# Attention heads of a graph network: two tiles in two-part fp16 instead of one, three rectified rows prepared five steps ahead, loads and joint in another order

**Profiler page.** How to read it: one execution, slowest core, us unless ns; L and a number is a source line. 1 busy time by engine, 2 the same in 40 slices (tenths; PEclk the granted TensorE clock), 3 DMA queues, 4 the chain that set the end, 5 groups by cost and what they waited for, 6 DMA issues and landing times.

```text
span 959.6 us, 16169 instructions
## 1 busy us (share of the span) xinstructions
PE 914.2 (95%) x6129; PEld 617.9 (64%) x6129; DVE 702.4 (73%) x1399; ACT 445.5 (46%) x445; POOL 40.2 (4%) x52
## 2 busy tenths in 40 slices
PE   5999999999999889999999999998998999999994
PEld 2444454444455589999999999994545665565541
DVE  5798975217556678999899988967696576776774
ACT  3672450110111278988988988975422212112110
POOL 0010000000000000000100100000000000000000
PEclk9999989999999879999999999999999999999996
DMA  9879020014220263434434333211000011121110
GB/s 356 346 165 344 32 86 2 0 34 156 67 78 29 70 183 96 81 103 103 88 87 102 82 100 63 58 29 58 0 1 1 31 41 42 40 80 40 43 50 17
DMA packets 23228, 81.14 MB, mean 85 GB/s; under 512 B 2611, under 2 KB 4019, under 8 KB 23182
## 3 DMA queue, kind: packets, MB, share of 16 engines
q1 hardware_dynamic: 19150, 61.00, 18.0%
q0 software_dynamic: 4032, 19.52, 10.4%
HBM read 57.08 MB, written 3.91 MB: 64 GB/s over the span
## 4 chain that ended last, share of the span: by engine, by line
PE 76%; DVE 10%; issue 5%; ACT 4%; DMA 3%; SPq 1%; ACTq 0%; POOL 0%; DVEq 0%
PE ps L1512 21%; PE ps L1460 17%; PE ps L1612 15%; PE ps L1629 9%; PE ps L1450 3%; DMA r_s<-in_adjT_dram 3%; PE ps L1659 2%; PE ps L1441 2%; PE ps L1432 1%; PE ps L1760 1%; DVE r_st L1173 1%; ACT r_st L679 1%; DVE bns L956 1%; PE ps L1682 1%; PE ps L1477 1%
## 5 line engine op out<-in xcount | busy, mean ns | idle before, releaser
L1612 PE MATMUL ps<-r_s,r_st 128*128 (+2 forms) x1760 | 200.5, 270 | 0.0
L1612 PEld LDWEIGHTS ps<-r_s,r_st 128*128 128x128 f32 (+1 forms) x1760 | 197.4, 189 | 0.9
L1208 DVE CUSTOM_DVE_ANT_0 r_at<-r_at,r_s 128x1354 f32<-128x1354 f32 x88 | 137.8, 1566 | 6.0 <-issue 3.1
L681 ACT ACTIVATE r_st<-ps 128x1408 f32<-128x1408 f32 x80 | 107.2, 1340 | 40.3 <-PE ps L1629 40.1
L1205 DVE SCALAR_TENSOR_TENSOR r_at<-r_at,es_pair 128x1354 f32<-128x1354 f32 x64 | 104.1, 1626 | 7.5 <-ACT r_at L711 3.4
L1512 PE MATMUL ps<-r_y,r_s 128*128 (+3 forms) x924 | 107.1, 277 | 0.8 <-DVE r_s L1326 0.8
L1512 PEld LDWEIGHTS ps<-r_y,r_s 128*128 128x128 f16 x924 | 69.0, 98 | 38.1 <-DVE r_s L1326 1.0
L1512 PE MATMUL ps<-r_at 128*128 128x512 f16 x363 | 82.7, 387 | 3.1 <-DVE r_at L1356 3.1
L1460 PE MATMUL ps<-r_xs,r_s 128*128 128x512 f16 x363 | 80.2, 385 | 0.0
L1460 PE MATMUL ps<-r_y,r_at 128*128 128x512 f16 x363 | 80.0, 379 | 0.0
L821 ACT ACTIVATE r_s<-r_s,nmax,k 128x1354 f32<-128x1354 f32 x11 | 16.7, 1516 | 119.3 <-DVE nmax L1351 119.3
(11 more groups left out here) (268 smaller groups left out, 1197.3 us busy)
## 6 DMA issues: line engine op xcount, KB each, us to landing
r_at<-r_at POOLq DMA_DIRECT2D x24, 677.0 KB, 5.3
r_st<-in_adj_dram SPq DMA_DIRECT2D x22, 677.0 KB, 4.0
r_at<-e_dst_rows SPq DMA_DIRECT2D x7, 1354.0 KB, 6.1
r_s<-in_adjT_dram SPq DMA_DIRECT2D x3, 2112.0 KB, 21.8
r_st<-in_adj_dram SPq DMA_DIRECT2D x6, 704.0 KB, 9.4
r_xs<-in_adj_dram SPq DMA_DIRECT2D x5, 704.0 KB, 10.7
r_y<-in_xT_dram SPq DMA_DIRECT2D x4, 704.0 KB, 11.7
out_dram<-r_x SPq DMA_DIRECT2D x10, 256.0 KB
```

Of the source, the lines that this page charges most:

```text
L681: nc.scalar.activation(PT[:, s % 2, :], src, ACT.Copy).then_inc(pt_ready, 1)
L1208: v.tensor_tensor_reduce(out=dst, in0=dst, in1=mask[:, t, :], scale=-1.0, scalar=BIG, op0=ALU.add, op1=ALU.min, accum_out=top).then_inc(g_ ...
L1612: last = mm(ps[0:w, bank, c0:c0 + HW], PT[:, s % 2, j * P:j * P + w], Wh[:, j, bass.ts(h, 1), :].rearrange("p h d -> p (h d)"), start=(j = ...
```

**Starting point.**

- time, median of 3 runs (lowest to highest): 961.81 us (959.81 to 964.0)
- the profiled execution: its time, its span: 961.43 us, 959.6 us
- TensorE matmul busy: 914.2 us (95%)
- VectorE busy: 702.4 us (73%)
- ScalarE busy: 445.5 us (46%)
- mean granted TensorE clock: 0.979

**Computes.**

```python
def _L2_gnn_ref(x, adj, W, a1, a2, W1, b1, W2, b2, W3, b3, W4, b4):
    ALPHA = 0.2
    NEG = -9000000000000000.0
    Wh = jnp.einsum('nf,hfd->hnd', x, W)
    e_src = jnp.einsum('hnd,hd->hn', Wh, a1)
    e_dst = jnp.einsum('hnd,hd->hn', Wh, a2)
    e = jax.nn.leaky_relu(e_src[:, :, None] + e_dst[:, None, :], ALPHA)
    e = jnp.where(adj[None] > 0, e, NEG)
    att = jax.nn.softmax(e, axis=-1)
    h = jnp.einsum('hnm,hmd->hnd', att, Wh)
    h = jax.nn.elu(h)
    enc = jnp.transpose(h, (1, 0, 2)).reshape(x.shape[0], -1)
    out = jax.nn.relu(enc @ W1.T + b1)
    out = jax.nn.relu(out @ W2.T + b2)
    out = jax.nn.relu(out @ W3.T + b3)
    out = out @ W4.T + b4
    return out
x = _layernorm(x + _L0_gnn_ref(x, adj, ...), axis=-1)
x = _layernorm(x + _L1_gnn_ref(x, adj, adj), axis=-1)
x = _layernorm(x + _L2_gnn_ref(x, adj, ...), axis=-1)
x = _layernorm(x + _L3_gnn_ref(x, adj, ...), axis=-1)
```

**Change tried.** The two-part tiles of a head become the third and the seventh (before: the second alone). The rectified rows are made for steps 5, 8 and 10 instead of 4, 7 and 9, five steps ahead instead of four, and their two buffers alternate over the six such rows of a pair of heads as one sequence. The low part is still written two steps after its tile, now ahead of the low part of the features, which moves from step 2 to step 3 (its high part from 0 to 1). The second part of a head's result is taken in the following head's step 4 instead of 5. The folded weights and the value weights are loaded when head 1 and head 2 have reached their ninth score, the last weight of the perceptron behind these, and the rows of heads 2 and 3 in between. At the joint, ScalarE makes the first rectified row before it takes the projection of tile 9 and no longer after the first exponential, the last x2 transpose is copied before the first row, and VectorE keeps the last x2 tile in step 10 of the first head.

```diff
-SPLIT = (1,)
-SOFT = (4, 7, 9)
-AHEAD = 4
+SPLIT = (2, 6)
+SOFT = (5, 8, 10)
+AHEAD = 5
...
+        soft_steps = [s for s in range(2 * T) if s % T in SOFT]
...
-                e = (hh + SOFT.index(t)) % 2
+                e = soft_steps.index(s) % 2
                 return E[:, e, :], nmax[:, 2 + e:3 + e]
...
-            sp.wait_ge(x2T_ps, T)
-            sp.wait_ge(x2_kept, T)
-            sp.dma_start(w4, w4T.rearrange("(k p) d -> p k d", p=P)).then_inc(ld_mlp, 16)
-
             sp.wait_ge(ed_ready, T)
...
-            sp.wait_ge(wh_ps, T)
+            sp.wait_ge(d_used, 1)
+            load_d(2, 0)
+            sp.wait_ge(g_ready, T + 9)
             sp.dma_start(M32, folded[0:D, :].rearrange("(k p) d -> p k d", p=P)).then_inc(ld_fold, 16)
             sp.dma_start(w_row, folded[D:D + 1, :][0].partition_broadcast(P)).then_inc(ld_fold, 16)
+            sp.wait_ge(d_used, 2)
+            load_d(3, 1)
+            sp.wait_ge(g_ready, 2 * T + 9)
             sp.dma_start(wv, wvT.rearrange("(k p) d -> p k d", p=P)).then_inc(ld_qkv, 16)
             sp.dma_start(v_row, bv[0].partition_broadcast(P)).then_inc(ld_bv, 16)
-            with sp.Fori(1, H // 2) as hp:
+            sp.wait_ge(x2_kept, T)
+            sp.dma_start(w4, w4T.rearrange("(k p) d -> p k d", p=P)).then_inc(ld_mlp, 16)
+            with sp.Fori(2, H // 2) as hp:
...
             tiles(act, project_out, 2)
             act.wait_ge(ay_done, T)
+            x2T_out(T - 1, 0)
             row_out(0)
-            x2T_out(T - 1, 0)
             row_out(1)
             row_out(2)
-            wh_out(T - 2, 1)
...
-                k = SOFT.index(t)
-                u = hh * T + SOFT[0] if k == 2 else (hh - 1) * T + SOFT[k + 1]
+                i = soft_steps.index(s)
+                u = soft_steps[i - 2] if i >= 2 else soft_steps[i - 2] - 2 * T
                 if u >= 0 or not first:
                     act.wait_ge(p_ready, hp * 2 * T + u + 1)
...
+            act.wait_ge(dve_g, 1)
+            leaky(0, SOFT[0])
+            wh_out(T - 2, 1)
...
-                    if t == 0:
+                    if t == 1:
                         h = 2 * hp + hh
...
-                    if t + AHEAD in SOFT:
+                    if t + AHEAD in SOFT and not (first and s == 0):
                         leaky(hp, s + AHEAD)
...
-                v.tensor_tensor(r_x[:, t, :], x2[:, b, :], brow[:], ALU.add).then_inc(x2_kept, 1)
+                if before_end(t, 1):
+                    keep_x2(t, b)
                 v.memset(junk[:], 0.0).then_inc(dve_ln1, 1)
...
-            KG = 1 + len(hard) + 2 * (3 + 1)
+            KG = 1 + len(hard) + 2 * (2 + 2 * len(SPLIT))
...
+                    if first and s == 3:
                         dve.wait_ge(ed_ps, T)
                         v.memset(ps[64:P, 7, :], 1.0).then_inc(pad_ready, 1)
+                    if first and s == T - 1:
+                        dve.wait_ge(x2_ready, T)
+                        keep_x2(T - 1, 0)
                     if t in SOFT:
-                        k = SOFT.index(t)
+                        i = soft_steps.index(s)
                         dve.wait_ge(g_ready, n)
-                        dve.wait_ge(soft_landed[(hh + k) % 2], 16 * (3 * hp + (hh * len(SOFT) + k) // 2 + 1))
+                        dve.wait_ge(soft_landed[i % 2], 16 * (len(SOFT) * hp + i // 2 + 1))
...
+                    if t - 2 in SPLIT:
+                        turn_lo(hp, s - 2)
                     if t == T - 1:
                         dve.wait_ge(g_ready, n + 1)
                         v.memset(junk[:], 0.0).then_inc(d_used, 1)
-                    if t == 2:
+                    if t == 3:
                         dve.wait_ge(wp_hi, h + 1)
...
-                    if t - 2 in SPLIT:
-                        turn_lo(hp, s - 2)
...
-                    if t == 5 and not (first and hh == 0):
+                    if t == 4 and not (first and hh == 0):
                         dve.wait_ge(o_done, h * T)
                         take_enc(ch, h - 1, 7, TA, T - TA).then_inc(enc_b, 1)
```

More of the change, by code:

```diff
@@ L305, in build @@
         hard = [s for s in range(2 * T) if s % T not in SOFT]
-        assert len(hard) % 4 == 0
+        soft_steps = [s for s in range(2 * T) if s % T in SOFT]
+        assert len(hard) % 2 == 0
         def score_buf(s):
@@ L508, in _ @@
                 for k in range(len(SOFT)):
-                    b = (h + k) % 2
+                    b = (h * len(SOFT) + k) % 2
                     pool.wait_ge(relu_part, len(SOFT) * h + k + 1)
@@ L696, in leaky @@
                     act.wait_ge(ld_d[hh], 16 * (hp + hh))
-                nc.scalar.activation(E[:, (hh + k) % 2, :], drow[:, hh, 0, :], ACT.Relu, scale=1.0 - LEAK,
+                nc.scalar.activation(E[:, i % 2, :], drow[:, hh, 0, :], ACT.Relu, scale=1.0 - LEAK,
                                      bias=es_pair[:, s:s + 1]).then_inc(relu_part, 1)
+            act.wait_ge(dve_g, 1)
+            leaky(0, SOFT[0])
+            wh_out(T - 2, 1)
             def exps(hp, ends=False):
@@ L709, in exps @@
                     if first and s == 1:
-                        act.wait_ge(pad_ready, 8)
+                        act.wait_ge(pad_ready, 7)
                     nc.scalar.activation(PR[s % 2][:, 0:N], src, ACT.Exp, scale=-1.0, bias=top).then_inc(p_ready, 1)
@@ L1104, in ln1, with keep_x2 @@
                     take_ed(t - 3, 1 - b)
+            def keep_x2(t, b):
+                v.tensor_tensor(r_x[:, t, :], x2[:, b, :], brow[:], ALU.add).then_inc(x2_kept, 1)
             def x2T_low(t, b):
@@ L1229, in scores @@
                 if first:
-                    ch(v.nop())
+                    for _ in range(1 + 2 * sum(u >= TA for u in SPLIT)):
+                        ch(v.nop())
                 assert ch.n == KG
```

**Predicted.** The prediction took TensorE to bound the heads, with VectorE taking over at about 37.5 us a head. Gains of 4.4 (heads), 1.4 (rectified row) and 0.5 (loads) summed to 6.3 us, giving 955.5 us, range 950.5 to 961.

**Outcome.** Run time stayed within half a per cent, up by 0.22%.

The changed kernel takes 963.54 us, median of 22 runs (961.51 to 964.68), against 961.83 for the kernel before in the same rounds: 1.0022 of it, with a 95% interval of 1.0013 to 1.0032. It is 0.2% slower, where 955.5 us was forecast. The ratios here compare executions at the usual speed (one of the kernel before took 985.26 us and is left out), so they need not be the exact quotient of the medians.

A forecast was written before the change was run, and what follows sets the result against it.

The forecast's parts named there:

- TensorE bounded the heads before: Attention heads: TensorE busy 37.68 of the 38 us a head takes, its pieces following one another without a break.
- VectorE would take over: Attention heads after the change: VectorE becomes the limit at about 37.5 us a head, with TensorE's share at 36.75.
- 1.15 had been put down against 2.40: Attention heads, TensorE: weighing a two-part tile takes 1.15 us, an ordinary tile 2.40 us.
- the 10.0 us forecast for eight heads: TensorE in the heads: one more two-part tile takes off 1.25 us in each of 8 heads, at most 10.0 us.
- VectorE's busy time was put at 36.5 us a head: Heads: VectorE rises from 34.4 us through another low part, 1.62, and result correction, 0.28 plus 0.2.
- The step that failed: Heads: VectorE's remaining waits and gaps estimated at 1.0 us a head, where it had 3.6 before.
- a gain of 4.4 us: All heads together: 0.5 to 0.6 us a head remains of TensorE's 1.25 once VectorE limits.
- 1.4 us to the rectified row: Joint: taking the 1.41 us row from ahead of the first exponential, while TensorE waits, gives about 1.4 us.
- 0.5 to the loads: Joint: moving the weight loads out gives perhaps 0.5 us, an estimate without a profile row.
- The way to the other side: Heads: high part and third rectified row's landing delay VectorE; 38.5 us a head, 966 us; chance of slower 0.08.

**Why the prediction was wrong.**

**The main cause: the second two-part tile of a head (ScalarE writes its fp16 high part, VectorE its low part) moved the limit of the heads from TensorE to VectorE and its exchange with ScalarE, and cost 9 to 11 us more than it saved.** With all of the change but that tile the kernel took 952.67 us, 0.9923 of the kernel before, where the whole change came to 1.0022; a head took 37.51 us with TensorE busy in all of 38 us, against 39.03 with both tiles and 38.04 before.

**What was right.** The prediction said that TensorE bounded the heads before, that the tile would take work off it, and that VectorE would take over. The tile is indeed weighed faster, in 0.97 us (first matmul at 519.13, next transposes at 520.10) where 1.15 had been put down against 2.40. TensorE's busy time doesn't confirm the 10.0 us forecast for eight heads: it fell by 12.7 us in the whole span, but mostly because the clock was low for less time, and in the heads, at full clock, from 37.70 to 37.05 us a head, 0.65 instead of 1.25. VectorE's busy time was put at 36.5 us a head; measured, 35.31 of 38 us in two stretches, times 39.03 / 38, is 36.3 (36.1 over the seven stretches from 373 to 639 us). That VectorE's time sets the head was shown by cutting the low part of the head's features by 0.67 us: the head became 0.67 us shorter.

**The step that failed.** The prediction gave VectorE 1.0 us a head for all its waits and gaps, "an estimate", though the profile before showed 3.6, and concluded 37.5 us a head and a gain of 4.4 us. Measured, 39.03 less 36.3 leaves 2.7 us. The term was mis-sized by 1.7 us a head, and with it the sign of the sum turned: -0.5 to -0.6 became +1.0 us a head, +7.9 us in eight heads. 1.2 us of the 2.7 is one wait: VectorE stands for ScalarE's high part of the seventh tile (6.8 us in 6 waits over 220 us); with the one tile of the kernel before this wait was 0.53 us (3.2 us in 6). The remaining 1.5 us is in small pieces: the gaps between the dependent operations that take a head's result (four a head, 0.15 to 0.27 us each), the copy at the head of each pass, the start of each operation.

**A term that was missing.** The prediction gave nothing to the new order inside the heads. With one two-part tile a head took 37.51 us against 38.04 before, though the weighing was the same. The prediction held that TensorE's pieces follow one another without a break, but in each head of the kernel before TensorE stood for 0.3 to 0.4 us for the low part, and up to that stand the chain of waits ran through ScalarE and VectorE (in one head for 10 us, from 567.9 to 578.3); with the new order the stand is gone. Without this gain, and that of the joint, the second tile's loss would have shown in full.

**Why the wait does not go away.** The low part stands in order behind ScalarE's high part and ahead of TensorE's weighing, and all three engines are over 80% busy. Written one step later, VectorE no longer waited for the high part, but TensorE then stood for the low part, 13.4 us in 6 waits, and a head took 38.91 us; the time was 1.0050 of the kernel before (1.0029 to 1.0072). In that kernel the granted clock also fell behind three of TensorE's stands, 1.7 us each, so part of its time is the clock's, and whether the later place helps at full clock is open. Plain VectorE work of 1.62 us at the same step, with no partner on another engine, cost nothing that showed (952.71 against 952.67 us) as long as one tile was in two parts. That kernel had neither the second correction of the result (0.28 + 0.21 us and its gaps) nor the wait; the loss needs one of these, or both, on top of the work. How much of it is the correction and how much the wait was not measured apart.

**Which engine to work on.** VectorE at 36.38 of 38 us did no harm in one kernel, and at 35.31 it set the time in another: its own share, compared between kernels, doesn't tell. The page "Perfetto Trace Analysis" of the Trainium skill, section "Identifying the Most-Contended Engine", compares the engines of one kernel: the one with the highest occupancy comes first, and TensorE is judged by its weight loads (or by its share of the peak rate) and not by matmul busy time. Read so, the traces agree, if narrowly: with both tiles VectorE's 35.31 us stand against 34.54 and 35.30 of weight loads in the two stretches of 38 us (35.81 and 36.25 of matmuls would have named TensorE), and with one tile and the extra work VectorE's 36.38 and 35.78 stand against 37.47 and 38.00. The section "Optimization Strategy" of the page has the next step, to find the gaps on the engine and what each waits for; here those are the 1.20 us before the low part and ScalarE's 2.08 us behind it, and they tell the two kernels apart more plainly.

**The joint.** The prediction gave 1.4 us to the rectified row made ahead of the first exponential and 0.5 to the loads. In the profiled executions the third tile's transposes came 5.3 us earlier. 3.25 us of this is the granted clock, 0.50 of 2.4 GHz in the kernel before where the changed kernel had 1.00: the second tile's transposes and the first weighing took 2.61 and 4.79 us against 1.42 and 2.64 (the third tile's transposes, behind this point, 2.52 against 1.37). 1.45 us is TensorE's shorter stand. Neither of the two causes named is shown to hold it. With the loads back in the joint the time stayed (1.0026, against 1.0022 for the whole change). With the row back behind the exponential it came to 1.0036 (1.0022 to 1.0050), not clear of the changed kernel's interval; TensorE stood for 1.87 us instead of 1.68, so the row holds 0.2 of the 1.45 us, and the clock was still 1.00 in that stretch. In the kernel before, the features' high part (0.90 us of ScalarE) also stood between the first two exponentials; the change takes it one step later. Whether this brings the rest, or another part of the joint's order (the last x2 transpose copied earlier, the last kept sum moved out), was not tried. Nor does each execution of the kernel before seem to have the whole slow stretch. Of 33 timed beside the experiments, 9 had a mean granted clock of 0.979 to 0.981 and took 962.0 us in the median, 24 had 0.983 to 0.987 and took 960.0; the profiled one had 0.979. So the 5.3 us are likely more than the joint gives in most executions.

**The way to the other side** was named half rightly. The prediction's rival had VectorE held up in every head by the high part and by the landing of the third rectified row, at 38.5 us a head and 966 us, and was taken for unlikely. The high part does hold it up; the landing doesn't: VectorE waited for landings in the kernel before (3.3 us in 3 waits from 380 to 600 us), in the changed kernel no such wait is left. The head came to 39.03, and the joint gave a part back.

**What to carry to other kernels.**

When work is moved from the bounding engine to another, don't compare busy times alone: take the receiving engine's present idle time, find from its waits which part has a reason that stays, and add the waits that the new operation brings with it. An operation that stands between two other busy engines costs its place in the order besides its duration. Where a change has two parts, the gain of one can be hidden by the loss of the other; here the version with one two-part tile is 0.8% faster than the kernel before.

**What the runs showed of the hardware.**

The granted clock of TensorE in the joint differed from kernel to kernel with little change of the work. It was 0.50 from 340 to 350 us before the change, where TensorE had just stood for 3.13 us, and 0.63 and 0.69 in the two stretches of 5 us from 325; in the changed kernel it was 0.80 and 0.86 there and 1.00 from 335 to 355, though TensorE stood for 1.68 us ahead of 338.75 and for 2.25 ahead of 349.72. With the row behind the exponential it was 1.00 up to 345 and 0.82 from 345 to 350 us, behind a stand of 2.11; the transposes at 349.92 took 2.18 us for 11 instead of 1.37. With the low part one step later, stands of 2.2 us in the heads were followed by 0.66 three times, and stands of 2.4 us by 1.00. So the length of the last stand alone did not decide it.

```profile
345.00:350.00 5.00, 2.89 (x33) 2.68 (x32) 5.00 (x7) 4.57 (x5) 0.85 (x1) 0.82 0.43 86
```

Transfers at 349 GB/s beside TensorE, VectorE and ScalarE (the loads back in the joint) left the time where it was, within 1.6 us.
